# Graph attention on one core: the one-hot compare reads its column numbers from SBUF instead of PSUM, and the transposes get a second PSUM bank

## What was changed

The compare on DVE now reads the column numbers straight from the bf16 tile in SBUF; the matmul that put them into bank 1, and its semaphore, are gone. The transposes of quad q go to bank q mod 2 instead of always to bank 0, and wait for the move of quad q - 2 instead of quad q - 1.

```diff
@@ semaphores
-        iota_psum = sem("iota_in_psum")
@@ ScalarE, move_T
-                act.activation(onehotT[:, j % 2, :], bank(0)[:, 0:CH // 2].bitcast(bf16), ACT.Copy).then_inc(ohT_ready, 1)
+                act.activation(onehotT[:, j % 2, :], bank(j % 2)[:, 0:CH // 2].bitcast(bf16), ACT.Copy).then_inc(ohT_ready, 1)
@@ PE
-            pe.matmul(bank(1)[:, 0:P], ident16[:, :], iota16[:, :], start=True, stop=True).then_inc(iota_psum, 1)
-
-            def transposes(q, j, first):
+            def transposes(q, j, first2):
                 pe.wait_ge(oh_ready, q + 1)
-                if not first:
-                    pe.wait_ge(ohT_ready, q)
+                if not first2:
+                    pe.wait_ge(ohT_ready, q - 1)
                 for t in range(G):
-                    ins = pe.transpose(bank(0)[:, t * P // 2:(t + 1) * P // 2].bitcast(bf16),
+                    ins = pe.transpose(bank(j % 2)[:, t * P // 2:(t + 1) * P // 2].bitcast(bf16),
                                        onehot[:, j % 4, t * P:(t + 1) * P], ident16[:, :])
@@
             for q in range(3):
-                transposes(q, q, q == 0)
+                transposes(q, q, q < 2)
@@ DVE, onehots
-                dve.tensor_tensor(oh, bank(1)[:, 0:P].unsqueeze(1).to_broadcast([P, G, P]),
+                dve.tensor_tensor(oh, iota16[:, :].unsqueeze(1).to_broadcast([P, G, P]),
                                   ring[:, j % 4, R_LOC, :].unsqueeze(2).to_broadcast([P, G, P]), ALU.is_equal
                                   ).then_inc(oh_ready, 1)
@@
-            dve.wait_ge(iota_psum, 1)
```

## The computation

```python
q = (embeds[rows] @ qTrans).reshape(e, h, hd)      # e = 400000, h = 8, hd = 16
k = (embeds[cols] @ kTrans).reshape(e, h, hd)
v = (embeds[cols] @ vTrans).reshape(e, h, hd)
att = jnp.clip(jnp.einsum('ehd,ehd->eh', q, k), -10.0, 10.0)
expAtt = jnp.exp(att)
attNorm = jax.ops.segment_sum(expAtt, rows, num_segments=n)[rows]
att = expAtt / (attNorm + 1e-08)
res = jax.ops.segment_sum((att[:, :, None] * v).reshape(e, d), rows, num_segments=n) + embeds
mu, var = jnp.mean(res, -1, keepdims=True), jnp.var(res, -1, keepdims=True)
out = (res - mu) * jax.lax.rsqrt(var + 1e-06) * ln_scale + ln_bias
# and at the end: layernorm(x + out)
```

## The kernel as it stood

| | |
|---|---|
| median of 3 runs | 4969.63 us (4967.84 to 4969.97) |
| profiled execution, its own time | 4969.63 us |
| its span | 4967.9 us |
| DVE busy | 3803.7 us (77%) |
| GpSimd (POOL) busy | 3168.6 us (64%) |
| PE matmuls busy | 2899.4 us (58%) |
| ScalarE (ACT) busy | 1637.8 us (33%) |
| L388, the gathers: x3224, mean of one | 948 ns |
| L847, the one-hot compare: x806, mean of one | 684 ns |
| L872, the weighting: x806, mean of one | 687 ns |

### One profiled run, no edit

How to read it: one execution, slowest core, us unless ns; L and a number is a source line. 1 busy time by engine, 2 the same in 40 slices (tenths; PEclk the granted TensorE clock), 3 DMA queues, 4 the chain that set the end, 5 groups by cost and what they waited for, 6 DMA issues and landing times.

```text
span 4967.9 us, 88869 instructions
## 1 busy us (share of the span) xinstructions
PE 2899.4 (58%) x17002; PEld 2581.8 (52%) x17003; DVE 3803.7 (77%) x8860; ACT 1637.8 (33%) x4136; POOL 3168.6 (64%) x3288
## 2 busy tenths in 40 slices
PE   0212546666666666666666666666666666666630
PEld 0211325565565665665665555665666656655530
DVE  9999997777777777777777777777777777777768
ACT  7776432222222222222222222222222222222225
POOL 0000017777777777777777777777777777777745
PEclk9655877778777777777777777777777777777755
DMA  1000223333333333333333333333333333333462
GB/s 35 0 0 4 87 65 105 105 105 105 105 105 105 105 105 105 105 105 105 105 104 105 105 105 105 105 105 105 105 105 105 105 105 105 105 105 105 101 70 81
DMA packets 208264, 458.73 MB, mean 92 GB/s; under 512 B 53994, under 2 KB 104678, under 8 KB 208102
## 3 DMA queue, kind: packets, MB, share of 16 engines
q0 software_dynamic: 154752, 422.78, 30.7%
q1 hardware_dynamic: 53478, 35.58, 2.4%
HBM read 438.90 MB, written 19.25 MB: 92 GB/s over the span
## 4 chain that ended last, share of the span: by engine, by line
DVE 25%; POOL 24%; DMA 23%; issue 22%; DVEq 2%; PE 1%; ACT 1%; POOLq 1%; SPq 0%; ACTq 0%
POOL kv L388 24%; DMA kv<-kv_rows,ring 23%; DVE acc L880 5%; DVE keys L723 5%; DVE keys L724 5%; DVE wgt L872 3%; DVE att L860 1%; DVE att L865 1%; DVE keys L970 1%; PE psum L587 1%; DVE keys L739 1%; DVEq L880 1%; DVE keys L740 1%; DVE keys L957 1%; DVE prod L856 1%
## 5 line engine op out<-in xcount | busy, mean ns | idle before, releaser
L388 POOL DMA_INDIRECT kv<-kv_rows,ring x3224 | 3057.6, 948 | 1253.8 <-issue 817.0
L645 PE MATMUL psum<-q_nodes,onehotT 128*128 x6448 | 1206.4, 345 | 1368.6 <-ACT onehotT L508 1366.0
L645 PEld LDWEIGHTS psum<-q_nodes,onehotT 128*128 128x128 f32 x6448 | 1015.8, 240 | 1562.0 <-issue 1562.0
L655 PE MATMUL psum<-wgt,onehot 128*128 128x136 f32 x6448 | 1328.1, 369 | 8.2 <-DVE wgt L872 8.2
L856 DVE TENSOR_TENSOR prod<-kv,psum 128x512 f32<-128x512 f32 x806 | 554.5, 688 | 981.7 <-DMA kv<-kv_rows,ring 950.6
L655 PEld LDWEIGHTS psum<-wgt,onehot 128*128 128x128 f32 x6448 | 1189.8, 267 | 9.1 <-DVE wgt L872 9.1
L502 ACT ACTIVATE wgt<-att 128x32 f32<-128x32 f32 x806 | 184.8, 229 | 2958.3 <-DVE att L865 2539.9
L880 DVE TENSOR_TENSOR acc<-acc,psum 128x136 f32 x3224 | 941.8, 292 | 112.7 <-PE psum L655 0.7
L872 DVE TENSOR_TENSOR wgt<-kv,wgt 128x512 f32<-128x512 f32 x806 | 553.4, 687 | 38.5 <-issue 34.5
L847 DVE TENSOR_TENSOR onehot<-psum,ring 128x512 bf16<-128x512 f32 x806 | 551.3, 684 | 0.0
L860 DVE TENSOR_REDUCE att<-prod 128x32 f32<-128x512 f32 x806 | 547.5, 679 | 0.1
(11 more groups left out here) (103 smaller groups left out, 1018.7 us busy)
## 6 DMA issues: line engine op xcount, KB each, us to landing
kv<-kv_rows,ring POOLq DMA_INDIRECT x3224
kv_rows<-wgt SPq DMA_DIRECT2D x98, 128.0 KB, 1.7
kv<-in_x SPq DMA_DIRECT2D x26, 448.0 KB, 4.2
out<-keys SPq DMA_DIRECT2D x13, 448.0 KB, 3.3
acc<-in_src SPq DMA_DIRECT2D x1, 1562.5 KB, 6.8
acc<-in_dst SPq DMA_DIRECT2D x1, 781.5 KB, 9.8
acc<-in_dst SPq DMA_DIRECT2D x1, 781.0 KB, 8.2
kv<-in_x SPq DMA_DIRECT2D x2, 384.0 KB, 3.7
```

Of the source, the lines that this page charges most:

```text
L388: pool.indirect_dma_start(kv[:, j, t, :], None, kv_dram, bass.IndirectOffsetOnAxis(ap=ring[:, j, R_IDX, t:t + 1], axis=0)).then_inc(gather ...
L645: ins = pe.matmul(bank(2 + j % 2)[:, t * D:(t + 1) * D], onehotT[:, j % 2, t * P:(t + 1) * P], q_nodes[:, bass.ds(at[t], D)], start=True, ...
L655: ins = pe.matmul(seg(j, t), onehot32[:, j % 2, t * P:(t + 1) * P], wgt[:, j % 2, t, :], start=True, stop=True)
```

## A guess before measuring

The prediction took GpSimd's gathers, 5.0 us a quad over 806 quads, as the bound. To 4970 us it added about 70 us of gathers stretched by the SBUF compare, after feedback: 5040 us, range 4990 to 5150.

## On the chip

Run time went up by 4.3%.

The changed kernel takes 5187.35 us (median of 4 runs, 5177.79 to 5189.24) against 4969.8 us before: ratio 1.0432, 95% interval 1.042 to 1.0445. It is 217 us slower, where 5040 us had been forecast with a range up to 5150 us.

What follows compares the result with a forecast made beforehand.

Steps and rivals of the forecast that it cites:

- GpSimd sets the pace: Loop over 806 quads: GpSimd issues one gather per 1.25 us, four a quad, so a quad costs 5.0 us.
- the second PSUM bank brings nothing: PE's transposes: PE waits only 0.8 us of 1000 before them, so a second bank frees nothing on the path.
- the compare keeps its duration: DVE's one-hot compare: 684 ns with one input in PSUM; SBUF-by-SBUF weighting takes 687 ns, so its duration should stay.
- the rule of the collision: GpSimd gathers starting inside DVE's SBUF-by-SBUF weighting end 0.82 us after it; the changed compare would stretch them likewise, 200 us at most.
- the relief by feedback: GpSimd against DVE: later gathers let DVE move ahead out of the overlap, cutting 0.25 to 0.08 us a quad, about 70 us.
- that divisor: In the feedback step: 1 + 2.25, as DVE hangs on gathers issued some two to three quads earlier; 0.25 becomes 0.08 us.
- the undivided 0.25 us: First gather of nearly every quad, inside the compare: average growth about 0.25 us before feedback, 806 x 0.25 = 200 us at most.

## Review

### Why the direction was right and the size wrong

**The main cause.** The loss is the stretching of GpSimd's gathers by DVE instructions with two SBUF inputs. With the compare reading its column numbers from SBUF and the single bank for the transposes kept, the kernel took 1.0431 times the time before; the full change took 1.0432 times. The gathers' mean went from 948 to 1014 ns, and 3224 x 66 ns = 213 us of the 217 us. With both the compare and the weighting given one input in PSUM, no gather was stretched and the kernel took 4961 us.

**That GpSimd sets the pace was right.** A gather every 1.25 us, four a quad, made 5.0 us a quad before; after, it is 5.27 us, and the kernel grew by just what the gathers grew. DVE's own busy time fell slightly, 3803.7 to 3795.6 us: it is not DVE's work that costs, but the moment at which it holds a gather up.

**That the second PSUM bank brings nothing was right.** Without it, the time is the same within the intervals (1.0431 against 1.0432), and PE's wait before its transposes was 0.8 us of 1000 both before and after.

**That the compare keeps its duration was right**: 684 ns before and after. So was the rule of the collision, that a gather which starts while an instruction with two SBUF inputs runs ends 0.82 us behind that instruction's end. Of 574 stretched gathers between 800 and 4700 us in the changed kernel, 569 end 0.81 to 0.83 us behind it. What the rule lacked is its edge: a gather that starts less than 0.04 us behind the instruction's start is not held up. The Trainium skill, SBUF — State Buffer, section "Who interferes with whom", says the same of two SBUF inputs: such an instruction "contends with a GpSimd instruction that reads SBUF". The trace agrees: a gather that started 0.31 us into the SBUF compare took 1.19 us, those inside the PSUM compare 0.95 us.

**The step that failed is the relief by feedback.** The prediction took 0.25 us of overlap per quad between gathers and compare, and divided it by 3.25 to 0.08 us, rounded up to 0.09 us (70 us in all), because a delayed gather lets DVE move ahead relative to GpSimd and out of the overlap. No run shows that divisor. Measured was 0.27 us per quad. That this lies near the undivided 0.25 us is a coincidence: it is the sum of two parts, 0.155 us from the compare and 0.114 us from the weighting.

- *What the gathers move into was left out.* The weighting also has two SBUF inputs, and it starts 0.60 us ahead of the compare. When GpSimd slipped behind the compare, the gather ahead of it slipped into the weighting: before, 0.02 reads per quad fell in the weighting, after, 0.48, and about half of these were held up. They cost 0.114 us per quad, about 92 us. With the weighting reading one input from PSUM the same SBUF compare took 5090 us instead of 5179 us: 89 us of the loss is this.
- *The relief itself was sized too large.* With the weighting harmless, the SBUF compare still cost 5090 - 4961 = 129 us, 0.16 us per quad, and not 0.09. The overlap had shrunk from 0.25 to 0.16 us, not to a third. The sum had assumed one steady offset. Instead quads alternate: in that run the weightings started at 3001.35, 3006.13, 3011.81 and 3016.64 us, 4.8, 5.7 and 4.8 us apart. Between 800 and 4700 us, 433 quads had their next weighting within 5.3 us, and in them gathers were stretched by 0.26 us a quad; in the 323 others by 0.02 us. So the relief comes in about every other quad. In the changed kernel the others are not spared. Its 395 quads of the first kind lost 0.29 us each to the compare and next to nothing (0.004 us) to the weighting; its 344 of the second kind lost 0.24 us each to the weighting and next to nothing (0.005 us) to the compare. That this swing comes from the lag of two to three quads between a gather and DVE's use of it was argued and not tried.

**What stays open.** Taking the weighting and the compare apart in time was meant to give DVE a free phase. With two adds between them the kernel took 5214 us, with three 5143 us, but the kernel before in the new order also took 5067 us. The adds waited, in part for PE's sums, so the spacing was 1.85 and 2.37 us instead of 1.2 and 1.65. Less the 1.25 us between gathers, 1.85 us is again the 0.60 us of the changed kernel, and 2.37 us leaves 1.12 us, so that the two instructions fall on nearly the same point between two gather starts; the times, 5214 and 5143 us, come in that order, but the moved adds cost time by themselves. It is also not shown that no position of DVE is free. Weighting and compare together run for 0.60 + 0.68 = 1.28 us, a little more than the 1.25 us between gathers, but the first 0.04 us and the last 0.13 us of each do not hold up a gather that starts there. By estimate that leaves two stretches of about 0.5 us, 1.0 us of 1.25.

### What to carry to other kernels

When GpSimd's indirect gathers set the pace, look at every DVE instruction for a second SBUF input, and mark in the timeline at which of them gathers start: a constant in PSUM may be there to keep gathers from being held up, and the instruction's own duration (684 ns either way here) will not show what moving it costs. How long one collision lasts can be read from rare cases already in the trace (here a few gathers of 1.2 to 1.4 us), and that held. Before dividing the overlap by a feedback, look at what stands next to it on both sides, since gathers carried out of one instruction can land in its neighbour; and keep the undivided price inside the range, unless a run shows the feedback.

### What was not expected of the hardware

A kernel can owe its speed to a phase. In the kernel before, the weighting could stretch gathers too, but only 0.02 reads per quad fell in it. The same instructions, with two adds moved, took 5067 us: 0.88 reads per quad fell in the weighting. Which of the two waits turns on hundredths of a microsecond. In the changed kernel a gather that started up to 0.04 us behind the weighting's start kept 0.95 us, and the weighting took up to 0.76 us instead of 0.68; one that started later waited for the whole rest of it (1.40 us in the timeline shown).
